# Where the softmax weights and the value sums live, and when a pair's stages run, in four graph layers on sparse neighbour lists

## The chip, the core and the metric

One core of a Trainium2 chip runs the whole program in one launch. TensorE (PE) multiplies matrices into PSUM, VectorE (DVE) and ScalarE (ACT) do elementwise work and reductions, GpSimd (POOL) and SyncE (SP) here mostly start DMA transfers. Each engine takes its instructions strictly in the order of its own list and waits at semaphores that other engines raise. The metric is the time of one execution on the device in microseconds (us); smaller is better.

## The reference

```python
x: (3327, 256) float32;  adj: (3327, 3327), about 0.24% ones, and the diagonal
def transformer(x, adj, ...):               # layers 0, 2 and 3 of the reference
    q, k, v = layer_norm(x, g1, be1) @ w_qkv     # 8 heads of 32
    scores  = where(adj != 0, q k^T / sqrt(32), -inf)
    x = x + softmax(scores) v @ w_proj + b_proj
    return x + gelu(layer_norm(x, g2, be2) @ w1 + b1) @ w2 + b2   # 256 -> 1024 -> 256
def gat(x, adj, ...):                       # layer 1 of the reference
    h = x @ Wt.T + bt;  s = leaky_relu(h @ Wa.T + ba)
    w = softmax(where(adj > 0, s, -9e15)) @ h
    return gamma * norm(x + w @ Wp.T + bp) + beta
x = transformer(x); x = gat(x); x = transformer(x); x = transformer(x)
```

## The kernel before

The kernel first turns the adjacency into lists of at most 24 neighbours for each node and sorts the nodes by their number of neighbours, into 26 tiles of 128 (up to about 275 us in the profile; a branch for denser graphs is not taken). The three transformer layers, called layer 0, 1 and 2 here (`layer0` to `layer2` in the code), then run as one software pipeline each. Layer 0 also computes the projection `gat_tile` for the layer that follows it, layer 1 the queries, keys and values of layer 2 (`qkv_turn`, `qk0`, `v0`, `qk1`, `v1`, `scatter`, `store_own`), and layer 2 stores the output (`store`).

**Edges.** A tile with c neighbour slots is cut into *duos*: duo 0 is the node itself, each further duo holds two slots (the last one may hold one). For every duo GpSimd gathers the neighbours' rows from HBM into a ring in SBUF, five duos ahead (L1339). VectorE multiplies them with the query (`scores_of`, L1202) and reduces over each head (`sums_of`, L1208). When all scores of a tile are there, three small steps subtract the largest (`softmax`, L1219, L1225, L1229), ScalarE takes the exponentials (`weigh`, L1137) and writes them into **PSUM**, bank `ps_q[t % 2]`. VectorE reads them there as weights: it multiplies the value rows (`values_of`, L1240), adds the two slots of the duo (L1249), and sums the weights (`denominator`, L1256). TensorE adds up the duos of a tile with identity matmuls (`gather_up`, L1061) in the one bank `ps_a`. At the tile's `end` VectorE divides the sum by the denominator (`normal_out`, L1271) and so frees `ps_a` for the next tile.

**Order.** `edge_steps` writes out one list of steps for all engines: `scores`, `values`, `softmax` and `end` of tiles, one duo a step. Within tile t's part stand three scores of t, then the values of t-1 mixed with the other scores of t, the softmax of t, and the `end` of tile t-2 inserted at place 2. So `gather_up` of the first duo of t-1 waits until t-2 has been divided.

**Stages of a pair.** Two tiles form a pair g. From the step after its second `end` a pair runs through dense stages at *ticks*; ten ticks are the steps up to the next pair's second `end`, some 26 steps, so that tick 10 of a pair is tick 0 of the next. All engines take the stages of a step after the step itself, and of two pairs the older first. TensorE: `turn_att` (transpose the attention), `project` (with the bias as a first matmul), `turn`, `up0` to `up3` (the 1024 hidden units in four parts), `down0` to `down3`. ScalarE evicts `turn_att` and `turn` (L1144, L294 and L295) and takes the gelu of each `up` (L1158). VectorE adds the projection to x (`norm`, L1290), takes statistics, scales (`normalise`, L262), and adds the second half (`residual`, L1301). GpSimd takes the reciprocal deviation (`deviation`).

`project`, `up0` and `up2` share PSUM bank `w0`; `up1` and `up3` share `w1`; `v0`, `v1` and the downs share `o1`. Each use waits until the use before it has been read (`w0_free` and so on). Exp and gelu are in different tables of ScalarE: before each change stands a table load. The transposed attention `attT` is the same buffer as the transposed input of the feed-forward part, `h2T`.

Between the ends of two pairs of layer 2 the steps are, for tiles of about equal size (s: scores, v: values, X: softmax, E: end; the older pair's stages carry -1):

```
E s[down0-1,turn_att] v v[project] s v v[down1-1,norm] s v[down2-1,deviation] s X s[down3-1] s E
  s[residual-1,normalise] v v[turn] v s v[up0,up1] v v s X s[up2,up3] s
```

Of the kernel before, what the change touches and what calls it, by code (L numbers as in the profile page):

```python
# [29 lines left out]
AHEAD = 5  # L30

# [59 lines left out]
def graph_layers(nc, x_d, adj_d, by_target_d, layers_d, gat_d, out_d, n_real):  # L91
# [33 lines left out]
    with ExitStack() as top:  # L125
# [37 lines left out]
        attT = h2T  # L163
# [21 lines left out]
        for name in (  # L185
# [8 lines left out]
                "variance_0", "variance_1", "rstd_0", "rstd_1", "xn", "t_full", "t_free", "w0_full", "w0_free", "w1_full", "w1_free", "o0_full", "o0_free", "v_full", "o1_free",  # L194
# [9 lines left out]
        def bank_of(stage):  # L204
# [11 lines left out]
            if stage in ("v0", "v1", "down0"):  # L216
                return ("o1",)
# [81 lines left out]

        def qkv_pe(pe, phase, n, stage, g):  # L300
# [5 lines left out]
            bank, c0, c1 = ("o0", 0, 2 * D) if stage[0] == "q" else ("o1", 2 * D, 3 * D)  # L306
# [5 lines left out]
            for k in range(KD):  # L312
                m = pe.matmul(ps_o[:, c0 // 512, 0:c1 - c0], h1T[:, k, i * P:(i + 1) * P], w_qkv[:, k, c0:c1],  # L313
                              start=(k == 0), stop=(k == KD - 1))
            m.then_inc(S["o0_full" if bank == "o0" else "v_full"], 1)

        def qkv_act(act, phase, n, stage, g):
# [18 lines left out]
            else:  # L336
                act.wait_ge(S["v_full"], n * T + t + 1)
                act.activation(kv_st[:, i, D:2 * D], ps_o[:, 1, 0:D], ACT.Copy).then_inc(S["o1_free"], 1)  # L338

        def qkv_sync(sync, phase, stage, g):  # L340
# [5 lines left out]
            sync.wait_ge(S["o1_free"], uses.no("o1", phase, stage, g))  # L346
# [3 lines left out]
        def store_own(sync, phase, g):  # L350

            for i in range(2):
                t = 2 * g + i
                sync.wait_ge(S["o0_free"], uses.no("o0", phase, f"qk{i}", g))
                sync.wait_ge(S["o1_free"], uses.no("o1", phase, f"v{i}", g))
                sync.dma_start(own_d[t * P:(t + 1) * P, :], kv_st[:, i, :]).then_inc(S[f"own_stored_{i}"], 16)

        def scatter_kv(pool, phase, g, table):

            for i in range(2):  # L360
                t = 2 * g + i
                pool.wait_ge(S["o0_free"], uses.no("o0", phase, f"qk{i}", g))
                pool.wait_ge(S["o1_free"], uses.no("o1", phase, f"v{i}", g))
# [512 lines left out]
        def edge_steps():  # L876

            steps, ended = [], None
            for t in range(T + 1):
# [11 lines left out]
                if t >= 2:  # L891
                    mixed.insert(2, ("end", t - 2, 0))
# [29 lines left out]
        def transformer_layer(L, table, next_table):  # L922
# [6 lines left out]
            with ExitStack() as ph:  # L929
                prod = sbuf("query_times_key", [P, 2, 2, D], F32, ph)  # L930
# [800 lines left out]
```

## Time and profile before

| | us |
|---|---|
| median of 3 runs | 1978.05 (1970.67 to 1979.26) |
| the profiled execution, its own time | 1971.87 |
| its span, first to last instruction | 1970.1 |
| TensorE, busy | 1439.9 (73%) |
| VectorE, busy | 1383.7 (70%) |
| GpSimd, busy | 1016.0 (52%) |
| ScalarE, busy | 599.6 (30%) |
| TensorE's mean granted clock | 0.858 |

The times above are of whole executions; all shares and waits come from the profiled one, which lies near the low end of the runs. Busy time is an average over stages with different limits: what a change is worth is read from the stage it touches. A matmul in float32 shows as two records of half the length. The clock column is the granted clock of TensorE as a share of its full 2.4 GHz, and 0.50 is its lower level, 1.2 GHz.

### The profile page before, as it was taken

Reading aid. Unit: us, or ns where it says so; the run is one execution under the profiler, and the core shown is the slowest. Engines: PE = TensorE matmul, PEld = TensorE weight load, DVE = VectorE, ACT = ScalarE, POOL = GpSimd, SP = SyncE. Lnnn points to the kernel's source line nnn. Section 1 sums busy time; section 2 is a strip of 40 time slices with the busy share of each in tenths; the row PEclk is TensorE's granted clock in tenths of the full one; section 3 lists DMA queues with packets and bytes.
Section 4 is the critical chain, followed back from the end, with each engine's and each line's share of the span. In section 5 each row is a group of like instructions: output and inputs, shape, how many; then the busy total and the mean of one; then the engine's idle time right before and its main releaser. Section 6 shows DMA issues by size and latency. Waiting matters only on the chain. (4 is left out here: it accounts for less than half of the span.)

```text
span 1970.1 us, 21580 instructions
## 1 busy us (share of the span) xinstructions
PE 1439.9 (73%) x6500; PEld 1066.2 (54%) x6500; DVE 1383.7 (70%) x3649; ACT 599.6 (30%) x1081; POOL 1016.0 (52%) x1167
## 2 busy tenths in 40 slices
PE   4777305988788885879358887889872689688866
PEld 2445102766676675845236665666651367566655
DVE  6888438888988725277398877877613988898860
ACT  4656100432344221124104332343320133143321
POOL 1000456776667444067575666666215565756661
PEclk9899655989898987979759998999995699898978
DMA  9999346666656353024565656665216555855530
GB/s 357 366 369 339 118 124 183 196 186 181 194 162 192 117 184 116 17 97 170 204 224 159 210 171 198 200 186 190 81 54 231 187 177 154 213 180 170 160 111 11
DMA packets 139502, 351.67 MB, mean 179 GB/s; under 512 B 32452, under 2 KB 63432, under 8 KB 136040
## 3 DMA queue, kind: packets, MB, share of 16 engines
q0 software_dynamic: 68336, 224.68, 37.9%
q1 hardware_dynamic: 65816, 121.83, 17.4%
q10 hardware_dynamic: 5216, 3.58, 0.6%
q8 instruction: 59, 0.97, 0.2%
q14 instruction: 75, 0.61, 0.1%
HBM read 286.59 MB, written 63.41 MB: 178 GB/s over the span
## 5 line engine op out<-in xcount | busy, mean ns | idle before, releaser
L1061 PE MATMUL ps_a<-edges_or_adjacency,identity_f 128*128 128x256 f32 x882 | 318.7, 477 | 333.1 <-DVE edges_or_adjacency L1240 236.0
L1339 POOL DMA_INDIRECT edges_or_adjacency<-node_rows,neighbour_rows x462 | 472.9, 1024 | 145.2 <-issue 132.7
L1061 PEld LDWEIGHTS ps_a<-edges_or_adjacency,identity_f 128*128 128x128 f32 x882 | 176.7, 226 | 426.9 <-DVE edges_or_adjacency L1240 252.9
L1202 DVE TENSOR_TENSOR query_times_key<-edges_or_adjacency 128x512 f32<-128x512 f32 (+1 forms) x441 | 270.1, 617 | 88.9 <-DMA edges_or_adjacency<-own_rows_by_place 43.5
L1095 PE MATMUL ps_w<-ff_input_transposed,w_and_w 128*128 128x256 f32 x1248 | 313.8, 409 | 8.4 <-ACT ff_input_transposed L295 8.4
L1107 PE MATMUL ps_o<-w_and_w,ff_hidden 128*128 128x256 f32 x1248 | 290.7, 384 | 0.0
L1095 PEld LDWEIGHTS ps_w<-ff_input_transposed,w_and_w 128*128 128x128 f32 x1248 | 259.0, 210 | 52.4 <-ACT ff_input_transposed L295 11.3
L1339 POOL DMA_INDIRECT edges_or_adjacency<-keys_and_values,neighbours x231 | 236.5, 1024 | 73.5 <-issue 69.9
L1240 DVE TENSOR_TENSOR edges_or_adjacency<-edges_or_adjacency,ps_q 128x512 f32<-128x512 f32 (+1 forms) x441 | 267.5, 607 | 7.3 <-ACT ps_q L1137 6.4
L1208 DVE TENSOR_REDUCE edge_scores<-query_times_key 128x16 f32<-128x512 f32 (+1 forms) x441 | 268.4, 610 | 2.6
L313 PE MATMUL ps_o<-w_qkv,qkv_input_transposed 128*128 128x512 f32 (+1 forms) x624 | 241.7, 525 | 28.9 <-issue 20.5
L1107 PEld LDWEIGHTS ps_o<-w_and_w,ff_hidden 128*128 128x128 f32 x1248 | 235.8, 191 | 40.1 <-issue 9.0
L271 POOL TENSOR_SCALAR reciprocal_deviation<-mean_and_variance 128x2 f32<-128x2 f32 x91 | 24.2, 266 | 392.2 <-DVE mean_and_variance L245 384.5
L313 PEld LDWEIGHTS ps_o<-w_qkv,qkv_input_transposed 128*128 128x128 f32 x624 | 118.4, 202 | 112.2 <-issue 106.2
L1158 ACT ACTIVATE ff_hidden<-ps_w,bias_and_norm_columns 128x256 f32<-128x256 f32 x312 | 128.0, 472 | 151.6 <-PE ps_w L1095 151.2
L1137 ACT ACTIVATE ps_q<-exponents 128x72 f32<-128x72 f32 (+4 forms) x78 | 18.7, 240 | 437.4 <-DVE exponents L1229 437.1
L1249 DVE TENSOR_TENSOR edges_or_adjacency<-edges_or_adjacency 128x256 f32<-128x256 f32 x330 | 139.8, 424 | 9.3
L1290 DVE TENSOR_TENSOR x_nodes<-ps_w,x_nodes 128x512 f32<-128x512 f32 x39 | 27.0, 691 | 119.4 <-PE ps_w L1078 119.4
L294 ACT ACTIVATE ff_input_transposed<-ps_t,bias_and_norm_columns 128x256 f32<-128x256 f32 x39 | 21.9, 562 | 252.8 <-PE ps_t L289 252.8
L541 DVE MAX8 edges_or_adjacency<-ps_q 128x8 f32<-128x256 f32 x171 | 67.6, 423 | 35.8 <-PE ps_q L491 24.4
L365 POOL DMA_INDIRECT node_rows<-kvq_to_store,half_row_of_place x26 | 26.8, 1032 | 123.0 <-ACT kvq_to_store L338 105.7
L334 ACT ACTIVATE kvq_to_store<-ps_o 128x256 f32<-128x256 f32 x78 | 30.0, 384 | 189.7 <-PE ps_o L313 163.9
(174 smaller groups left out, 1915.1 us busy)
## 6 DMA issues: line engine op xcount, KB each, us to landing
edges_or_adjacency<-adj_by_target_tile SPq DMA_DIRECT2D x26, 1664.0 KB, 10.7
own_rows_by_place<-kvq_to_store SPq DMA_DIRECT2D x52, 384.0 KB, 2.3
edges_or_adjacency<-own_rows_by_place SPq DMA_DIRECT2D x52, 384.0 KB, 4.4
adj_transposed<-edges_or_adjacency SPq DMA_DIRECT2D x6, 1664.0 KB, 13.7
node_rows<-kvq_to_store SPq DMA_DIRECT2D x26, 384.0 KB, 7.2
edges_or_adjacency<-node_rows,neighbour_rows POOLq DMA_INDIRECT x462, 3.8
w_and_w<-L_w SPq DMA_DIRECT2D x6, 1024.0 KB, 8.4
edges_or_adjacency<-keys_and_values,neighbours POOLq DMA_INDIRECT x231, 3.7
```

The source lines that it names most:

```text
L313: m = pe.matmul(ps_o[:, c0 // 512, 0:c1 - c0], h1T[:, k, i * P:(i + 1) * P], w_qkv[:, k, c0:c1], start=(k == 0), stop=(k == KD - 1))
L334: act.activation(kv_st[:, i, 2 * D:3 * D], ps_o[:, 0, 0:D], ACT.Copy)
L541: d = dve.max(cand[:, t, 8 * (k + half):8 * (k + half) + 8], fill_banks[f % 4][:, half * SEGMENT:(half + 1) * SEGMENT])
L1061: pe.matmul(ps_a[:, 0:D], identf[:], ring[:, k % RING, 0, D:2 * D], start=(j == 0), stop=(j == duos[t] - 1)).then_inc(S["spread"], 1)
L1095: m = pe.matmul(ps_w[:, c % 2, j * 2 * P:(j + 1) * 2 * P], w_1[:, k, f * P:(f + 1) * P], h2T[:, k, :], start=(k == 0), stop=(k == KD - 1))
L1107: m = pe.matmul(ps_o[:, 1, i * D:(i + 1) * D], ffh[:, f, i * P:(i + 1) * P], w_2[:, f, :], start=False, stop=(i == 1 and f == KF - 1))
L1158: a = act.activation(ffh[:, f, :], src, ACT.Gelu_apprx_tanh, bias=cols[:, cb1 + f:cb1 + f + 1])
L1202: dve.tensor_tensor(prod[:, k % 2, 0:n, :], ring[:, k % RING, 0:n, 0:D], q, ALU.mult).then_inc(S["product"], 1)
L1208: dve.tensor_reduce(score[:, t % 2, first_slot(j) * HEADS:(first_slot(j) + n) * HEADS], prod[:, k % 2, 0:n, :].rearrange("p i (h c) -> p ( ...
L1240: last = dve.tensor_tensor(v, v, w.unsqueeze(3).to_broadcast([P, n, HEADS, HD]), ALU.mult)
L1249: last = dve.tensor_tensor(of[:, 0, :], of[:, 0, :], of[:, 1, :], ALU.add)
L1339: pool.indirect_dma_start(ring[:, k % RING, i, :], None, kv_d[table], bass.IndirectOffsetOnAxis(ap=nbr_kv[table][:, t, c:c + 1], axis=0)). ...
```

## The change

The exponentials go back into the SBUF tile `expo` in place of `ps_q`, and VectorE reads its weights there. The sums of tile t go to `ps_q[t % 2]`, so two tiles alternate and `gather_up` waits only for the end of tile t-2. The values `v0` and `v1` get a bank count of their own, `v`: in layer 1 the bank is `ps_a`, elsewhere still `ps_o[:, 1]`. `attT` is a tile of its own. The `end` of tile t-2 stands at place 5 instead of 2. All three layers now use 18 ticks per pair (15, 16 and 15 before), with the stages at new ticks.

```diff
+END_AT = 5
-        attT = h2T
-            if stage in ("v0", "v1", "down0"):
+            if stage in ("v0", "v1"):
+                return ("v",)
+            if stage == "down0":
                 return ("o1",)
+        def v_bank(phase):
+            return ps_a[:] if phase == "layer1" else ps_o[:, 1, :]
@@ qkv_pe, qkv_act, qkv_sync, store_own, scatter_kv: o1_free of the values becomes v_free
-            bank, c0, c1 = ("o0", 0, 2 * D) if stage[0] == "q" else ("o1", 2 * D, 3 * D)
+            bank, c0, c1 = ("o0", 0, 2 * D) if stage[0] == "q" else ("v", 2 * D, 3 * D)
+            into = ps_o[:, 0, :] if bank == "o0" else v_bank(phase)
@@ edge_steps
-                    mixed.insert(2, ("end", t - 2, 0))
+                    mixed.insert(min(END_AT, len(mixed)), ("end", t - 2, 0))
@@ transformer_layer
+                attT = sbuf("attention_transposed", [P, KD, 2 * P], F32, ph)
-                first_down, lag = (13, 16) if L == 1 else (10, 15)
-                mlp = [(0, "turn_att"), (1, "project"), (2, "norm"), (3, "deviation"), (5, "normalise"), (6, "turn"), (7, "up0"), (7, "up1"),
-                       (9, "up2"), (9, "up3"), (first_down, "down0"), (lag - 3, "down1"),
-                       (lag - 2, "down2"), (lag - 1, "down3"), (lag, "residual")]
-                after = {0: [(2, "gat_turn"), (3, "gat_tile0"), (5, "gat_tile1")],
+                lag = 18
+                mlp = [(0, "turn_att"), (1, "project"), (4, "norm"), (5, "deviation"), (7, "normalise"), (8, "turn"), (9, "up0"), (10, "up1"),
+                       (11, "up2"), (12, "up3"), (13, "down0"), (14, "down1"), (15, "down2"), (16, "down3"), (lag, "residual")]
+                after = {0: [(1, "gat_turn"), (2, "gat_tile0"), (3, "gat_tile1")],
                          1: [(0, "qkv_norm"), (1, "qkv_deviation"), (3, "qkv_normalise"), (4, "qkv_turn"), (5, "qk0"), (5, "v0"), (6, "qk1"),
-                             (6, "v1"), (7, "scatter"), (7, "store_own")],
+                             (7, "v1"), (9, "scatter"), (9, "store_own")],
@@ gather_up
-                        if j == 0 and T0 + t >= 1:
-                            pe.wait_ge(S["a_free"], T0 + t)
-                        pe.matmul(ps_a[:, 0:D], identf[:], ring[:, k % RING, 0, D:2 * D], start=(j == 0),
+                        if j == 0 and T0 + t >= 2:
+                            pe.wait_ge(S["a_free"], T0 + t - 1)
+                        pe.matmul(ps_q[:, t % 2, 0:D], identf[:], ring[:, k % RING, 0, D:2 * D], start=(j == 0),
@@ weigh
-                        act.activation(ps_q[:, t % 2, 0:c], expo[:, t % 2, 0:c], ACT.Exp).then_inc(S["weight"], 1)
+                        act.activation(expo[:, t % 2, 0:c], expo[:, t % 2, 0:c], ACT.Exp).then_inc(S["weight"], 1)
@@ ScalarE, turn_att: waits for w0_full of project of g-1; turn: for w1_full of up3 of g-1
@@ softmax
-                        if T0 + t >= 2:
-                            dve.wait_ge(S["weight"], T0 + t - 1)
+                        if t >= 2:
+                            bg.complete(chain_of["sum", t - 2])
@@ values_of, denominator: w = expo[:, t % 2, ...] in place of ps_q[:, t % 2, ...]
@@ normal_out: ps_q[:, i, 0:D] in place of ps_a[:, 0:D]
```

Worked out from `edge_steps` and the ticks, a pair of equal tiles in layer 2 now reads

```
E s[up1-1,turn_att] v v[up2-1,project] s v s[up3-1] X s[down0-1] s s v[down1-1,norm] v E
  v[down2-1,deviation] s v[down3-1] v v v s[normalise] X s[residual-1,turn] s s v[up0] v
```

and for pairs 7 to 9 its beginning is `E v[up1-1,turn_att] s v[up2-1,project] s v s[up3-1] X s[down0-1] s s v[down1-1,norm]`. Layer 0 adds `gat_tile0-2` before `up1-1` and `gat_tile1-2` before `up2-1`; layer 1 adds `qkv_normalise-2` before `up2-1`, `qkv_turn-2` before `up3-1`, `qk0-2, v0-2` before `down0-1`, `qk1-2` before `down1-1` and `v1-2` before `down2-1`.

## Rows read from the trace of the kernel before

**Rows 1.** The page, busy time and share of each engine
```profile
PE 1439.9 (73%) x6500; PEld 1066.2 (54%) x6500; DVE 1383.7 (70%) x3649; ACT 599.6 (30%) x1081; POOL 1016.0 (52%) x1167
```

**Rows 2.** Windows, steady stretch of layers 0, 1 and 2: length; busy us (instructions); clock
```profile
340.00:690.00 350.00, 295.83 (x1268) 233.84 (x1268) 294.19 (x693) 126.32 (x235) 226.67 (x234) 0.90 0.60 176
1020.00:1400.00 380.00, 322.90 (x1296) 243.57 (x1297) 305.91 (x749) 136.90 (x257) 237.95 (x252) 0.93 0.60 184
1560.00:1900.00 340.00, 284.33 (x1150) 221.06 (x1150) 295.44 (x696) 110.22 (x183) 221.76 (x224) 0.90 0.60 175
```

**Rows 3.** VectorE's waits, 275 to 690 us, layer 0: total us, times, longest
```profile
DVE x_nodes L1290 <- PE ps_w L1078: 23.9, 11, 3.9
...
DVE attention_pair L1271 <- PE ps_a L1061: 17.7, 9, 5.1
...
DVE edges_or_adjacency L1240 <- ACT ps_q L1137: 5.7, 7, 1.0
```

**Rows 4.** VectorE's waits, 955 to 1420 us, layer 1
```profile
DVE x_nodes L1290 <- PE ps_w L1078: 45.0, 12, 5.8
...
DVE attention_pair L1271 <- PE ps_a L1061: 14.0, 9, 4.5
...
DVE x_nodes L1301 <- PE ps_o L1107: 10.5, 9, 2.6
```

**Rows 5.** VectorE's waits, 1490 to 1925 us, layer 2
```profile
DVE x_nodes L1290 <- PE ps_w L1078: 23.4, 11, 3.5
...
DVE attention_pair L1271 <- PE ps_a L1061: 16.2, 10, 4.4
```

**Rows 6.** Timeline, one pair of layer 2: start us, us, engine, line, [idle before]
```profile
1820.16 3.62 PE L1095 MATMUL ps_w<-ff_input_transposed,w_and_w 128*128 128x256 f32 x16
...
1824.72 0.68 DVE L1208 TENSOR_REDUCE edge_scores<-query_times_key 128x16 f32<-128x512 f32 x1
...
1825.32 0.68 DVE L1202 TENSOR_TENSOR query_times_key<-edges_or_adjacency 128x512 f32<-128x512 f32 x1
...
1825.86 0.60 PE L289 MATMUL ps_t<-identity_f,attention_pair 128*128 128x128 f32 x4
...
1825.91 0.68 DVE L1240 TENSOR_TENSOR edges_or_adjacency<-edges_or_adjacency,ps_q 128x512 f32<-128x512 f32 x1
...
1826.63 0.42 DVE L1249 TENSOR_TENSOR edges_or_adjacency<-edges_or_adjacency 128x256 f32<-128x256 f32 x1
...
1827.49 1.99 PE L1078 MATMUL ps_w<-w_proj,ff_input_transposed 128*128 128x256 f32 x8
...
1844.12 1.28 ACT L1158 ACT_TABLE_LOAD   x1
...
1847.47 0.84 ACT L1158 ACTIVATE ff_hidden<-ps_w,bias_and_norm_columns 128x256 f32<-128x256 f32 x2 [2.07 <-PE ps_w L1095]
...
1851.35 0.21 ACT L1137 ACTIVATE ps_q<-exponents 128x48 f32<-128x48 f32 x1
```

**Rows 7.** Groups by form, VectorE, 275 to 1970 us: count | busy us, mean ns
```profile
L1202 DVE TENSOR_TENSOR query_times_key<-edges_or_adjacency 128x512 f32<-128x512 f32 x330 | 224.2, 684 | 33.4 <-DMA edges_or_adjacency<-node_rows,neighbour_rows 18.5 <-DMA edges_or_adjacency<-keys_and_values,neighbours 10.9 <-issue 0.8
...
L1240 DVE TENSOR_TENSOR edges_or_adjacency<-edges_or_adjacency,ps_q 128x512 f32<-128x512 f32 x330 | 221.8, 672 | 0.8
...
L1225 DVE TENSOR_REDUCE largest_scores<-exponents 128x8 f32<-128x72 f32 x12 | 3.3, 273 | 0.0
...
L1256 DVE TENSOR_REDUCE denominators<-ps_q 128x8 f32<-128x72 f32 x12 | 2.7, 225 | 0.0
```

**Rows 8.** Windows, 561 to 569 us, columns as in the second group
```profile
561.00:565.00 4.00, 0.85 (x3) 0.30 (x2) 3.97 (x11) 0.00 (x0) 3.09 (x4) 1.00 0.79 252
565.00:569.00 4.00, 3.67 (x11) 2.67 (x12) 3.90 (x8) 1.02 (x2) 2.97 (x4) 0.60 0.71 204
```

**Rows 9.** The page, costliest groups: GpSimd's gathers
```profile
L1339 POOL DMA_INDIRECT edges_or_adjacency<-node_rows,neighbour_rows x462 | 472.9, 1024 | 145.2 <-issue 132.7
```

**Rows 10.** One line, GpSimd's gathers of layers 0 and 2: ns min/median/max
```profile
L1339 POOL DMA_INDIRECT edges_or_adjacency<-node_rows,neighbour_rows x462: 942/947/1482, 272.3 to 1880.9; - x154
```

More of the change, by code:

```diff
@@ L312, in qkv_pe @@
             for k in range(KD):
-                m = pe.matmul(ps_o[:, c0 // 512, 0:c1 - c0], h1T[:, k, i * P:(i + 1) * P], w_qkv[:, k, c0:c1],
+                m = pe.matmul(into[:, 0:c1 - c0], h1T[:, k, i * P:(i + 1) * P], w_qkv[:, k, c0:c1],
                               start=(k == 0), stop=(k == KD - 1))
@@ L337, in qkv_act @@
                 act.wait_ge(S["v_full"], n * T + t + 1)
-                act.activation(kv_st[:, i, D:2 * D], ps_o[:, 1, 0:D], ACT.Copy).then_inc(S["o1_free"], 1)
+                act.activation(kv_st[:, i, D:2 * D], v_bank(phase)[:, 0:D], ACT.Copy).then_inc(S["v_free"], 1)
         def qkv_sync(sync, phase, stage, g):
@@ L345, in qkv_sync @@
             sync.wait_ge(S["o0_free"], uses.no("o0", phase, f"qk{i}", g))
-            sync.wait_ge(S["o1_free"], uses.no("o1", phase, stage, g))
+            sync.wait_ge(S["v_free"], uses.no("v", phase, stage, g))
             sync.dma_start(rows_d[t * P:(t + 1) * P, 0:3 * D], kv_st[:, i, :]).then_inc(S[f"kv_stored_{i}"], 16)
@@ L354, in store_own @@
                 sync.wait_ge(S["o0_free"], uses.no("o0", phase, f"qk{i}", g))
-                sync.wait_ge(S["o1_free"], uses.no("o1", phase, f"v{i}", g))
+                sync.wait_ge(S["v_free"], uses.no("v", phase, f"v{i}", g))
                 sync.dma_start(own_d[t * P:(t + 1) * P, :], kv_st[:, i, :]).then_inc(S[f"own_stored_{i}"], 16)
@@ L362, in scatter_kv @@
                 pool.wait_ge(S["o0_free"], uses.no("o0", phase, f"qk{i}", g))
-                pool.wait_ge(S["o1_free"], uses.no("o1", phase, f"v{i}", g))
+                pool.wait_ge(S["v_free"], uses.no("v", phase, f"v{i}", g))
                 at = bass.IndirectOffsetOnAxis(ap=kv_row[table][:, t:t + 1], axis=0)
@@ L1142, in feed_forward @@
                             if g > 0:
-                                act.wait_ge(S["w1_full"], uses.no("w1", phase, "up3", g - 1))
+                                act.wait_ge(S["w0_full"], uses.no("w0", phase, "project", g - 1))
                             act.activation(attT[:].rearrange("p k n -> p (k n)"), ps_t[:], ACT.Copy).then_inc(S["t_free"], 1)
@@ L1146, in feed_forward @@
                             weights_landed(act)
-                            act.wait_ge(S["w0_full"], uses.no("w0", phase, "project", g))
+                            if g > 0:
+                                act.wait_ge(S["w1_full"], uses.no("w1", phase, "up3", g - 1))
                             scaled_out(act, h2T, cg2, cbe2, uses.no("t", phase, stage, g))
@@ L1254, in denominator @@
                         b, c = t % 2, slots[t] + 1
-                        w = ps_q[:, b, 0:c * HEADS].rearrange("p (c h) -> p h c", h=HEADS)
+                        w = expo[:, b, 0:c * HEADS].rearrange("p (c h) -> p h c", h=HEADS)
                         dve.tensor_reduce(den[:, b, 0, :], w, AX_X, ALU.add).then_inc(vec.sem, vec.one())
```

6 lines of the change are left out of this document (3 added, 3 removed).

## The prediction, made before the change was run

> **What bounds the kernel now.** The page comes first: TensorE is busy 73% of the span and VectorE 70% [rows 1], so no engine is full. The windows show where this matters. In the steady stretches of the three layers VectorE is busy 294 of 350, 306 of 380 and 295 of 340 us, and TensorE 296, 323 and 284 [rows 2]. Two engines at 80 to 87% that wait for each other in turn: a gain must come from their waits. I read VectorE's waits by layer, since every step of the edge list passes through VectorE. It waits for `project` at L1290 for 23.9, 45.0 and 23.4 us, for the last `gather_up` at L1271 for 17.7, 14.0 and 16.2 us, and in layer 1 for the last `down` at L1301 for 10.5 us [rows 3 to 5]. Together that is 150.7 us. For the exponentials (L1240 behind ScalarE) it waits only 5.7 us, in layer 0 [rows 3].
>
> **What the change removes.** The second bank and the later `end` give TensorE some three more steps to finish a tile, a step being 1.1 to 1.2 us of VectorE: a score duo costs 1.19 (from 1824.72 to 1825.91), a value duo 0.72 until the addition plus about 0.34 of the addition's 0.42, so 1.06 [rows 6]. The longest L1271 wait is 5.1 us [rows 3], the mean 1.6 (47.9 us in 28 waits). In the new order only `up0` (1.81, half of the 3.62 for two ups [rows 6]) stands close ahead of an `end`, so I take all 47.9 away. `norm` now stands three ticks after `project`, some eight steps or 9 us, against a longest wait of 5.8 [rows 4]: all 92.3 us of L1290 go. In layer 1 `down3` comes two ticks ahead of `residual`, but TensorE has the query, key and value matmuls of an older pair in between; of the 10.5 us I keep 5. With the 5.7 of L1240, counted anew below, the gross gain is 150.7 + 5.7 - 5 = 151 us. What is late next is the question.
>
> **What it adds: the exponentials queue behind three ups.** ScalarE runs in order. In the old order nothing but the eviction of `turn_att` stands between the pair's second `end` and the next softmax of an odd tile. In the new one stand the gelus of `up1`, `up2` and `up3`, and `project` sits between them on TensorE in bank `w0`, where it must wait for the gelu of `up2` of the same step. I follow one pair of the 7-to-9 type in layer 2, with zero at the start of L1271. TensorE's items: an up 1.81, a transpose group about 0.43 to the next start, `project` 2.15 with its bias (1.99 for eight records [rows 6], less their overlap, plus the bias), a gather of two records about 0.43. ScalarE: gelu 0.84 a pair, table load 1.28, exp 0.21 [rows 6], each some 0.2 after its matmul.
> VectorE goes on at 0.84 and has the first value duo at 2.0. Gather to 2.45, `up1` to 4.25, `turn_att` to 4.7, the second value's gather to 5.1, `up2` to 6.9, its gelu to 7.9, `project` to 10.15, gather to 10.6, `up3` to 12.4, its gelu to 13.4, the table load to 14.7, exp to 14.9. VectorE meanwhile has three value duos (3.2), three score duos of the odd tile, the last with one slot (3.1), three of the next tile (3.1), and the softmax steps (0.6): with 0.84 it stands at 10.9, where `values` needs the weights. It waits 4.0 us. In pairs 1 to 4 `up1` starts right behind `up0` at 1.7, the chain ends at about 14.5, and VectorE stands at 10.8 to 11.4: 3.5 us. Pair 10 has one score more after `up3` (2.8); pair 11 has about 3.5; pairs 0 and 5 (its tile has 24 slots, so the softmax is far off) have none. Per layer: 4 x 3.5 + 4 x 4.0 + 2.8 + 3.5 = 36, say 37. Layer 0 has two small `gat_tile` products ahead of `up3`, about 0.5 each, on 10 pairs: 47. Layer 1 has a transpose more on TensorE (0.43) but 0.75 more work on VectorE: 34. Sum: 118 us. The bounds are 0, if ScalarE got there in time, and 30 x 5.8 = 174, if one up in each chain ran at half clock (1.81 more). I take 118, since each term is a row and the order is fixed.
>
> **TensorE's clock.** From 561 to 565 us TensorE was busy 0.85 of 4 us, and in the next 4 the granted clock was 0.60, so at its lower level for most of it [rows 8]; today that falls on gathers. In the new order TensorE has nothing but a transpose between `down3` and `up0`, about 8 us, and the low level will sometimes fall on an up of the chain. Bounds 0 and 56 (the 174 less the 118); I take 8, as `up0` and the idle time ahead of it absorb most.
>
> **VectorE's own work.** The weights' operand moves to SBUF. L1202 with both inputs in SBUF takes 684 ns, L1240 with one in PSUM 672 [rows 7]: 12 ns x 330 + 4 x 111 is 4.4 us. The strided reduction L1225 from SBUF takes 273 ns, L1256 from PSUM 225 [rows 7], which may be the maximum's or the memory's doing: 0 to 78 x 0.055 = 4.3. I take 9 us in all, bounds 0 and 9. The Trainium skill ("VectorE: DVE Perf Modes", The TRN2 errata) gives a fixed 58 cycles for an SBUF source and 120 for a PSUM source at 0.96 GHz; by that 519 reads would each lose 65 ns, 34 us less, and the sum would be 1908. The two rows of rows 7 speak against it.
>
> **The rest.** `attT` as a tile of its own, `v0`/`v1` apart from the downs, and the wait of `turn` on `up3` instead of `project` remove waits of ScalarE and TensorE that no row shows as large; nothing, as the chains above hold them. SP's queue keeps its own-row loads and only its dense check moves three steps; nothing. GpSimd's `scatter` moves from tick 23 to 27, `deviation` from 3 to 5, each behind gathers that are five duos ahead; nothing, while VectorE's period stays above GpSimd's. The end of each layer gets three ups more after the last `end` (3 x 1.81 = 5.4 each, 16 in all at most), but loses a wait at that end and lets the older pair's downs run beside the last pair's statistics; between -15 and +16 I take -4.
>
> **Sum.** -151 + 118 + 8 + 9 - 4 = -20 us on the profiled execution's own 1971.87: 1952. The runs before have their median 6 us higher, so this is 1% under it; I leave the prediction at 1952. Under 0.5%, some 10 us, is what a measurement of this kernel can't tell from no change (1968 to 1988).
>
> **Rivals.**
> 1. *The exponentials are in time* (0.15). VectorE would lose nothing there: 1952 - 118 - 8 = 1826 at the most, and with half the wait 1890; then GpSimd (below) binds at some pairs, so 1840 to 1915. For it: today the same wait is only 5.7 us. Against it: today no up stands between.
> 2. *The new wait outgrows the old ones* (0.18). It decides at 118 + 20 = 138 us, or 4.6 a pair; above that the kernel is slower. One of the three ups at half clock in each of 30 pairs adds 1.81, 54 us: 1952 - 8 + 54 = 1998; in two of three pairs it is 1980. For it: rows 8, and the 8 us of little work ahead of `up0`. Against it: `up0` itself may take the low level.
> 3. *GpSimd's gathers become the bound* (0.07). They take 947 ns in the median but 1024 on the mean, up to 1482 [rows 9, 10]. In this trace the long ones lie beside L1202. If L1240 with both inputs in SBUF does the same, 693 gathers x 77 ns = 53 us of GpSimd's time come again. Its busy time is 227 of 350 us [rows 2] with 0.3 between gathers, about 83% used, so this costs VectorE 0 unless the period falls by over 10%; then up to 53: 2005. The Trainium skill ("GPSIMD Engine Reference", Specifications) says that GpSimd's SBUF interfaces contend with VectorE instructions that have two SBUF inputs; by it the long gathers are explained, and the sum is the same until GpSimd binds.
> 4. *The multiplies get shorter with no operand in PSUM* (0.03). If the 0.72 us from L1240 to its addition fell to the 0.59 between L1202 and the next instruction [rows 6], 330 duos would save 43 us, and 9 us would not be added: 1900. Against it: L1202 itself takes no less than L1240 [rows 7], and the 0.72 holds the wait for L1240's own end. The errata section named above is the rule that would have it so.
> 5. *Nothing changes* (0.15): the waits only move, 1968 to 1988, the new 138 for the old 138.
>
> **How the numbers follow.** The forecast, 1930 to 1968, has 0.42. Faster by over 0.5%: 0.42 + 0.15 + 0.03 = 0.60. The same: 0.15 and 0.05 of rival 2: 0.20. Slower: 0.13 of rival 2 and 0.07 of rival 3: 0.20. The range, 1892 to 1996, holds the forecast, rivals 4 and 5, most of rival 2 and the upper part of rival 1. The chain's prices, 118 with bounds 0 and 174, make most of it; the likeliest case alone has 1930 to 1968.
>
> **What would show it.** In the waits after: L1290 and L1271 near nothing, and L1240 behind ScalarE's exponential at 35 to 50 us a layer, in waits of 2.5 to 5. In the timeline: `project` some 1.1 us behind `up2`, a load of the exp table right behind the gelu of `up3`. Groups: weights' multiply at 684 ns, denominators at 225 to 280. Windows: the clock at 0.50 near `up0`. Wrong would be a wait of over 20 us left at L1290 (then TensorE's lag is larger than the eight steps), an exponentials' wait under 50 or over 160 us, or VectorE waiting for gathers (L1202 behind DMA) for over 60 us.

## The result

| | us |
|---|---|
| before, median of 19 runs | 1971.85 (1962.7 to 1979.26) |
| after, median of 19 runs | 1982.27 (1975.39 to 1989.87) |
| ratio after to before | 1.0055, 95% interval 1.004 to 1.0071 |
| the profiled execution after, its own time and its span | 1978.89, 1977.1 |

The change makes the kernel 0.55% slower. The forecast was 1% faster.

**The profile after.** The page first, the row that answers to [rows 1]:

```profile
PE 1420.0 (72%) x6500; PEld 1047.9 (53%) x6500; DVE 1385.6 (70%) x3649; ACT 529.1 (27%) x1027; POOL 1046.7 (53%) x1167
```

VectorE does the same work in the same time (1385.6 against 1383.7). ScalarE loads its tables less often. The waits must tell. VectorE's waits after, 275 to 690 us (layer 0): total us, times, longest, for [rows 3].

```profile
DVE edges_or_adjacency L1247 <- ACT exponents L1143: 48.3, 9, 7.6
DVE query_times_key L1209 <- DMA edges_or_adjacency<-node_rows,neighbour_rows: 16.5, 10, 4.1
...
DVE x_nodes L1297 <- PE ps_w L1084: 0.5, 1, 0.5
```

The same for 955 to 1420 us (layer 1), for [rows 4], and for 1490 to 1925 us (layer 2), for [rows 5]:

```profile
DVE edges_or_adjacency L1247 <- ACT exponents L1143: 46.7, 11, 7.1
...
DVE query_times_key L1209 <- DMA edges_or_adjacency<-keys_and_values,neighbours: 15.9, 9, 4.7
DVE x_nodes L1308 <- PE ps_o L1113: 12.0, 8, 2.5
```

```profile
DVE edges_or_adjacency L1247 <- ACT exponents L1143: 43.9, 10, 7.3
...
DVE query_times_key L1209 <- DMA edges_or_adjacency<-node_rows,neighbour_rows: 14.1, 8, 2.9
...
DVE x_nodes L1297 <- PE ps_w L1084: 2.2, 1, 2.2
```

L1247 is the old L1240 (values times weights), L1297 the old L1290 (`norm`), L1308 the old L1301 (`residual`), L1278 the old L1271 (`normal_out`). The waits at `norm` and at the ends are gone; in their place stands one wait for the exponentials per pair, up to 7.6 us. Taken from the first to the last second `end` of each layer, the stretches are 386.4, 417.2 and 378.3 us before and 392.0, 411.4 and 385.4 after: +6.9 together, against +7.0 for the whole span. So the loss is in the steady part. The sums of VectorE's listed waits in these stretches, in us:

| VectorE waits for | before | after | |
|---|---|---|---|
| `project`, at `norm` | 92.3 | 3.2 | -89.1 |
| the last `gather_up`, at `end` | 53.7 | 2.9 | -50.8 |
| `down3`, at `residual` | 10.5 | 14.7 | +4.2 |
| the exponentials | 6.3 | 141.6 | +135.3 |
| gathered rows | 6.8 | 21.5 | +14.7 |
| the deviation | 16.0 | 18.2 | +2.2 |
| sum | | | +16.5 |

Of these 16.5, 9.6 are not seen in the length. Most of it is work that now lies outside the stretches: VectorE takes 2284 instructions in them for 2307 before and is busy 960.1 us for 968.4.

**One pair after**, layer 2, the type that the prediction walked through. The timeline: start us, us, engine, line, [idle before].

```profile
1805.48 0.70 PE L1067 MATMUL ps_q<-edges_or_adjacency,identity_f 128*128 128x256 f32 x2 [2.92 <-DVE edges_or_adjacency L1247]
1806.01 3.44 PE L1101 MATMUL ps_w<-ff_input_transposed,w_and_w 128*128 128x256 f32 x8
...
1807.48 0.41 DVE L1278 TENSOR_TENSOR attention_pair<-ps_q,denominators 128x256 f32<-128x256 f32 x1
...
1810.04 1.89 PE L1101 MATMUL ps_w<-ff_input_transposed,w_and_w 128*128 128x256 f32 x8
...
1814.56 0.84 ACT L1165 ACTIVATE ff_hidden<-ps_w,bias_and_norm_columns 128x256 f32<-128x256 f32 x2 [1.27 <-PE ps_w L1101]
...
1815.66 0.37 PE L1081 MATMUL ps_w<-bias_rows_in_three_parts,three_rows_of_ones 3*128 3x512 bf16 x1 [1.13 <-ACT ff_hidden L1165]
...
1816.27 0.25 DVE L1236 TENSOR_TENSOR exponents<-exponents,largest_scores 128x96 f32<-128x96 f32 x1
...
1820.15 0.84 ACT L1165 ACTIVATE ff_hidden<-ps_w,bias_and_norm_columns 128x256 f32<-128x256 f32 x2 [4.75 <-PE ps_w L1101]
...
1821.01 1.28 ACT L1143 ACT_TABLE_LOAD   x1
1822.30 0.28 ACT L1143 ACTIVATE exponents<-exponents 128x96 f32<-128x96 f32 x1
1822.62 0.42 DVE L1247 TENSOR_TENSOR edges_or_adjacency<-edges_or_adjacency,exponents 128x256 f32<-128x256 f32 x1 [4.88 <-ACT exponents L1143]
```

The softmax is ready for ScalarE at 1816.5, but the exponential starts at 1822.30, behind the gelu of `up3` and a table load. Counted from L1278's start the weights come at 15.1 us (forecast 14.9), and VectorE arrives at 10.3 (10.9). `up0` takes 3.44 us, nearly twice the 1.89 of the next up. In the windows the granted clock is 0.51 there (1.2 GHz) and 1.00 (2.4 GHz) for the next one; TensorE had stood idle for 2.92 us right ahead. Length; busy us (instructions); clock:

```profile
1806.10:1809.30 3.20, 3.20 (x9) 2.13 (x7) 2.80 (x8) 0.21 (x1) 2.38 (x3) 0.51 0.74 209
1810.20:1811.80 1.60, 1.60 (x10) 1.35 (x9) 1.56 (x4) 0.13 (x1) 1.30 (x2) 1.00 0.89 302
```

### The profile page after: what moved, and what is told of

Read it like the earlier page. It is cut to its first block and busy times, and to the rows that moved or that the text cites. A ratio compares the mean times of both kernels' runs of the same rounds, so it can differ in the third digit from the quotient of the medians.

```text
span 1977.1 us, 21458 instructions
## 1 busy us (share of the span) xinstructions
PE 1420.0 (72%) x6500; PEld 1047.9 (53%) x6500; DVE 1385.6 (70%) x3649; ACT 529.1 (27%) x1027; POOL 1046.7 (53%) x1167
## 5 line engine op out<-in xcount | busy, mean ns | idle before, releaser
L1346 POOL DMA_INDIRECT edges_or_adjacency<-node_rows,neighbour_rows x462 | 484.1, 1048 | 144.7 <-issue 136.1
L1067 PE MATMUL ps_q<-edges_or_adjacency,identity_f 128*128 128x256 f32 x882 | 307.4, 453 | 348.3 <-DVE edges_or_adjacency L1247 249.4
L1067 PEld LDWEIGHTS ps_q<-edges_or_adjacency,identity_f 128*128 128x128 f32 x882 | 170.1, 215 | 443.8 <-DVE edges_or_adjacency L1247 271.8
L1247 DVE TENSOR_TENSOR edges_or_adjacency<-edges_or_adjacency,exponents 128x512 f32<-128x512 f32 (+1 forms) x441 | 271.2, 615 | 142.5 <-ACT exponents L1143 141.6
L1209 DVE TENSOR_TENSOR query_times_key<-edges_or_adjacency 128x512 f32<-128x512 f32 (+1 forms) x441 | 272.0, 618 | 104.4 <-DMA edges_or_adjacency<-own_rows_by_place 43.8
L1101 PE MATMUL ps_w<-ff_input_transposed,w_and_w 128*128 128x256 f32 x1248 | 330.4, 414 | 15.1 <-ACT ff_input_transposed L297 15.1
L1346 POOL DMA_INDIRECT edges_or_adjacency<-keys_and_values,neighbours x231 | 244.0, 1056 | 73.9 <-issue 68.6
L319 PE MATMUL ps_o<-w_qkv,qkv_input_transposed 128*128 128x512 f32 (+1 forms) x520 | 217.2, 550 | 30.6 <-ACT qkv_input_transposed L297 15.5
L319 PEld LDWEIGHTS ps_o<-w_qkv,qkv_input_transposed 128*128 128x128 f32 x520 | 97.8, 202 | 99.1 <-issue 94.2
L1143 ACT ACTIVATE exponents<-exponents 128x72 f32<-128x72 f32 (+4 forms) x78 | 21.0, 269 | 482.9 <-DVE exponents L1236 482.5
L1308 DVE TENSOR_TENSOR x_nodes<-ps_o,x_nodes 128x512 f32<-128x512 f32 x39 | 26.8, 686 | 84.3 <-PE ps_o L1113 84.3
L522 ACT ACTIVATE edges_or_adjacency<-edges_or_adjacency 128x3328 fp8e4<-128x3328 int32 x26 | 77.3, 2978 | 23.5 <-issue 13.3
L275 POOL TENSOR_TENSOR reciprocal_deviation<-reciprocal_deviation,minus_half 128x2 f32<-128x2 f32 x91 | 78.9, 867 | 7.6
L1084 PE MATMUL ps_w<-w_proj,attention_transposed 128*128 128x256 f32 x312 | 82.0, 408 | 0.0
```

What stands on the lines that cost most here:

```text
L275: pool.tensor_tensor(nw_2[:, of, 0, :], nw_2[:, of, 0, :], minus_half[:], ALU.pow).then_inc(S[f"rstd_{of}"], 1)
L319: m = pe.matmul(into[:, 0:c1 - c0], h1T[:, k, i * P:(i + 1) * P], w_qkv[:, k, c0:c1], start=(k == 0), stop=(k == KD - 1))
L1067: pe.matmul(ps_q[:, t % 2, 0:D], identf[:], ring[:, k % RING, 0, D:2 * D], start=(j == 0), stop=(j == duos[t] - 1)).then_inc(S["spread"], 1)
L1084: m = pe.matmul(ps_w[:, 0, i * D:(i + 1) * D], attT[:, k, i * P:(i + 1) * P], w_proj[:, k, :], start=False, stop=(i == 1 and k == KD - 1))
L1101: m = pe.matmul(ps_w[:, c % 2, j * 2 * P:(j + 1) * 2 * P], w_1[:, k, f * P:(f + 1) * P], h2T[:, k, :], start=(k == 0), stop=(k == KD - 1))
L1209: dve.tensor_tensor(prod[:, k % 2, 0:n, :], ring[:, k % RING, 0:n, 0:D], q, ALU.mult).then_inc(S["product"], 1)
```

## The experiments

Each ratio is to the kernel before on the same chip, with its 95% interval. "Waits" are sums over the three stretches between the ends.

**1. Which part of the change does it?** `buffers_only` has the new buffers, the old ticks and `END_AT = 2`; `buffers_end5` adds only the later end.

```diff
-END_AT = 5                                     # buffers_only alone
+END_AT = 2                                     # buffers_only alone
-lag = 18
-mlp = [(0, "turn_att"), (1, "project"), (4, "norm"), (5, "deviation"), (7, "normalise"),
...
+first_down, lag = (13, 16) if L == 1 else (10, 15)
+mlp = [(0, "turn_att"), (1, "project"), (2, "norm"), (3, "deviation"), (5, "normalise"),
...
```

> The buffers of the change (weights in SBUF, two banks for the sums, a tile for the turned attention, a bank count for the values) with the stages' ticks and the end's place of the kernel before. Theory (the later end and the ticks do both the good and the harm): within 8 us of the kernel before; the wait at the end of a tile (47.9 us) stays, since the end stands where it stood; 0 to 9 us more of VectorE's own work. Rival (the SBUF operand slows VectorE and GpSimd): 10 to 30 us slower than before, with VectorE's waits for gathers up from 29 us by 10 or more.

> As the kernel with the buffers alone, and the end of a tile at place 5 instead of 2; the ticks of before. Theory: the 47.9 us of waits at the end of a tile go, most of them; the projection comes as late as before, so the wait for it stays near 92 us or takes over up to half of the 48; 10 to 45 us faster than before. Rival (VectorE waits for TensorE's work as a whole, wherever it waits): no faster than the kernel with the buffers alone, by 5 us, as the 48 us turn up at the projection.

`buffers_only`: 1972.39 us, ratio 1.0005 (0.9989 to 1.0021). Its waits are nearly the old ones: 91.1 at `norm`, 43.8 at the ends (53.7 before), 7.1 for the exponentials. The new buffers by themselves, the second PSUM bank among them, give no time. `buffers_end5`: 2053.82 us, ratio 1.0406 (1.0374 to 1.0437). Neither theory had a slower kernel. The waits at the ends fall to 9.5, but those for the exponentials are 91.1, in 53 waits for 78 tiles, and those at `norm` 118.6. Layer 0, for 275 to 690 us:

```profile
DVE edges_or_adjacency L1248 <- ACT exponents L1144: 35.0, 17, 5.1
DVE x_nodes L1298 <- PE ps_w L1085: 31.1, 9, 6.1
```

The ticks count from the second `end`. Moving it by three steps moves every stage of the pair three steps nearer to the softmax, which stays where it is. That the later end, added to the buffers, costs 4% is the first sign of the cause.

**2. The later end taken back in the changed kernel.**

```diff
-END_AT = 5
+END_AT = 2
```

> The changed kernel with the end of a tile at place 2 of the next tile's steps, as before the change, in place of 5: buffers, ticks and everything else as changed. The ticks count from the second end, so the chain of ups, project and exponentials starts three steps earlier, while the softmax and the first values that need its weights stay where they are. Theory A (what the change lost is the nearness of its chain to the softmax): VectorE has 3.2 to 3.5 us more before it needs the weights, the sum of the exponentials' waits falls from 142 to 30 to 60, the waits for the last gather_up at the ends return with less than 20 us because of the second bank, and the time is 1885 to 1925. Theory B (the later end is what removed the waits at the ends, the second bank alone does not): these return with 40 us or more, as they have 44 us in buffers_only, and the time is 1930 to 1960.

1886.43 us (1880.89 to 1888.07), ratio 0.9551 (0.9531 to 0.9572). The waits for the exponentials are 25.0, 19.7 of them in layer 1; those at the ends 2.4, less than theory A allowed. The stages of a pair, three steps earlier against the softmax, in layer 2:

```profile
1721.50 3.72 PE L1101 MATMUL ps_w<-ff_input_transposed,w_and_w 128*128 128x256 f32 x16 [1.19 <-ACT ff_input_transposed L297]
...
1723.12 0.42 DVE L1278 TENSOR_TENSOR attention_pair<-ps_q,denominators 128x256 f32<-128x256 f32 x1
...
1733.87 0.84 ACT L1165 ACTIVATE ff_hidden<-ps_w,bias_and_norm_columns 128x256 f32<-128x256 f32 x2 [5.18 <-PE ps_w L1101]
...
1734.73 1.28 ACT L1143 ACT_TABLE_LOAD   x1
...
1736.67 0.24 DVE L1236 TENSOR_TENSOR exponents<-exponents,largest_scores 128x96 f32<-128x96 f32 x1
...
1736.95 0.28 ACT L1143 ACTIVATE exponents<-exponents 128x96 f32<-128x96 f32 x1 [0.94 <-DVE exponents L1236]
...
1738.45 0.39 DVE L1247 TENSOR_TENSOR edges_or_adjacency<-edges_or_adjacency,exponents 128x256 f32<-128x256 f32 x1
```

ScalarE is done with gelu and table at 12.9 us after L1278's start and now waits 0.94 us for VectorE's own L1236; VectorE takes the weights at 15.3 us in place of 10.3, without a wait. Two things changed: VectorE has 5.0 us more work in between, and the chain is 1.9 shorter, because `up0` and `up1` run together at full speed ahead of the end (16 records in 3.72 us). `up0` runs at half clock ahead of three ends alone, the first of each layer, where it did ahead of 20 in the changed kernel, so a part of the gain may go by the clock (experiment 6). The four kernels make a table of ratios:

| | end at place 2 | end at place 5 |
|---|---|---|
| old ticks | 1.0005 | 1.0406 |
| new ticks | 0.9551 | 1.0055 |

Under either ticks the later end costs 4 to 5 points, and at either place the new ticks gain 3.5 to 4.5. The cell at the lower left is the fastest kernel of the study.

**3. The chain cut at its end.** `exp_before_gelu`: ScalarE takes the gelu of `up3` after the next exponentials. `exp_before_two` holds back the eviction of `qkv_turn` in layer 1 too, at most until `qk0`.

```diff
 weigh(t)
+while late:
+    feed_forward(*late.pop(0))
...
-    feed_forward(stage, g)
+    if stage == "up3" and u < step_of["softmax", T - 1, 0]:   # exp_before_two: stage in ("up3", "qkv_turn")
+        late.append((stage, g))
+    else:
+        feed_forward(stage, g)
```

> The changed kernel with one edit on ScalarE's list alone: the gelu of up3 is taken behind the next softmax's exponentials instead of ahead of them; TensorE's and VectorE's lists stay. Theory (the exponentials are late because they queue behind the gelu of up3, which waits for TensorE): the wait at the values' multiply falls from 141.6 us to under 40, since the exponentials are then ready some 0.5 us after VectorE wants them, and the time falls by 60 to 110 us, less what the gathers give back; waits for gathers (46.5 us now) grow to 60 or 80. Rival (VectorE and TensorE are bound by each other anyway and the wait only moves): the time stays within 10 us and the waits turn up again at the projection or the residual, L1297 and L1308 of the changed kernel.

1908.01 us (1905.89 to 1912.14), ratio 0.9681 (0.9659 to 0.9702). The waits for the exponentials are 33.8, so the queue in ScalarE is the mechanism; 48.3 now stand at `residual`. The waits for gathered rows were expected to grow and did not (21.3 within the layers for 21.5). Of the 33.8, 29.1 are in layer 1:

```profile
DVE edges_or_adjacency L1253 <- ACT exponents L1143: 29.1, 11, 4.8
```

> exp_before_gelu (1908 us) with one thing more: in layer 1 ScalarE also takes the eviction of qkv_turn of the older pair after the exponentials that follow. Theory A (the 29 us of waits for exponentials that were left in layer 1 come from that eviction, which stands behind up3's turn on TensorE): they fall below 12 us, and the time is 1893 to 1902. Theory B (they come from something else, or the held eviction makes the query and key matmuls late, which stand ahead of the downs): layer 1 keeps its length of 408 us between its first and last end within 4 us, and the time stays at 1904 to 1912.

1904.94 us, ratio 0.9658 (0.9641 to 0.9674): no different from its parent. The waits for the exponentials in layer 1 fall to 5.7, as theory A has it, but those at `residual` rise from 28.8 to 53.2, and layer 1 keeps its 408 us (408.1 and 408.4), as theory B has it. In layer 1 VectorE then waits for TensorE's downs, which stand behind the matmuls that need the held eviction.

**4. The chain cut at its front and in its middle.** Two kernels that only move ticks of the changed one, and one that joins the first with `exp_before_gelu`.

```diff
 ups_earlier:  -(10, "up1"), (11, "up2"), (12, "up3")   +(9, "up1"), (10, "up2"), (11, "up3")
 up3_first:    -(12, "up3")                             +(11, "up3")
```

> The changed kernel with up1 at tick 9 in place of 10, up2 at tick 10 in place of 11 and up3 at 11 in place of 12, all else as it is. Between the second end and the first values of the odd tile only up2 and up3 are then left. Theory A (the wait for exponentials is the length of the chain behind that end): the chain is shorter by one up (1.8 us) and the wait of project for the gelu (1.1 us), the sum of the exponentials' waits falls from 142 to 60 to 80, some 10 to 20 us of it come back as waits at the ends (normal_out for the last gather_up, since two ups now stand ahead of the second end), and the time is 1925 to 1950. Theory B (TensorE as a whole is late, and the place of the ups only names the wait): the waits for the ends take all of it, and the time stays at 1975 to 1988.

1907.42 us, ratio 0.9661 (0.9639 to 0.9684), better than theory A: the waits for the exponentials are 50.3, and none came back at the ends (2.8).

> The changed kernel with up3 at tick 11 in place of 12, so that TensorE takes it in the same step as up2 and project, ahead of project; nothing else is moved. Theory A (project stands in the chain in front of up3 and costs 1.8 us of matmuls and 1.1 us of waiting for the gelu of up2, and one value's gather of 0.4 goes behind up3 too): each exponentials' wait is about 3.3 us shorter, their sum falls from 142 to 40 to 60, and the time is 1890 to 1915, if no more than 10 us comes back at norm, which waits for project. Theory B (ScalarE's own work sets the chain): the sum stays above 110, the time above 1955.

1919.0 us, ratio 0.9715 (0.9693 to 0.9738): near theory A, a little short of it. The waits for the exponentials are 61.1, 37.4 of them in layer 1, and those at `norm` only 5.5, though `project` now comes behind `up3`. So `project` in front of `up3` was worth 80 us of the 141.6.

> exp_before_gelu (1908 us) and ups_earlier (1907 us) in one kernel. Each took most of the exponentials' waits away by itself; what is left is 34 us in the one and 50 in the other, 29 and 28 of it in layer 1. Theory A (what is left in the two is cut by the other edit): the sum of the waits falls below 15 us and the time is 1880 to 1898. Theory B (both have come to the next limit, TensorE's lateness at residual and GpSimd's gathers): the time stays at 1900 to 1910 and the waits at L1308's line (residual behind down3) are above 100 us.

1897.79 us, ratio 0.9608 (0.9583 to 0.9633). The time is at theory A's upper end, but the waits for the exponentials are 27.8, not under 15: in layers 0 and 2 they are 1.3, in layer 1 still 26.5. Neither theory had that; the two edits don't help each other in layer 1.

**5. The table load.** The gelu is replaced by adding the bias, so this kernel leaves the gelu out of the computation.

```diff
-a = act.activation(ffh[:, f, :], src, ACT.Gelu_apprx_tanh, bias=...)
+a = act.activation(ffh[:, f, :], src, ACT.Identity, bias=...)
```

> The changed kernel with the gelu replaced by adding the bias alone: the gelu is left out of the computation, and with it the two table loads of each pair of exponentials and gelus. Theory A (the table load of 1.28 us stands in the chain project, up3, gelu, table load, exponentials): each of the 30 exponentials' waits is about 1.3 us shorter, their sum falls from 142 to about 105, and the time from 1982 to about 1944. Theory B (ScalarE has time to load the table while it waits for up3, or TensorE is as late for another reason): the sum of the waits stays above 130 and the time above 1970.

1954.54 us, ratio 0.9912 (0.989 to 0.9935). The waits fall by 39.1 to 102.5, 1.3 us for each pair, as theory A has it; the time is 10 us above its 1944, and 12.3 of the 39.1 come back at `residual` in layer 1. Each wait gets shorter by the 1.28 us of one load, no more. The Trainium skill ("ScalarE: Activation LUTs", What ACT_TABLE_LOAD costs) gives 1283 ns for the load, with which the rows agree, and a drain of some 1380 ns beside it; in the timeline of the pair above the load starts 0.02 us after the gelus end and the exponential 0.01 us after the load, so none is seen.

**6. TensorE's clock.** Unused matmuls keep TensorE busy ahead of `up0`.

```diff
+if L != 1 and g > 0 and stage in ("normalise", "turn"):     # filled_less: 1 <= g <= 4
+    for _ in range(6 if stage == "normalise" else 4):       # filled_less: 3 and 1
+        pe.matmul(ps_a[:, 0:D], identf[:], w_proj[:, 0, :], start=True, stop=True)
```

> The changed kernel, in which TensorE also takes six float32 matmuls (128x256) at the tick of normalise and four at the tick of turn, for pairs 1 and later of layers 0 and 2. Their result goes to a bank that is free in these layers and is not used: this kernel has work added and leaves nothing out. Theory A (the ups of the chain run at half clock because TensorE has had little to do since down3): up0 takes 1.8 us again in place of 3.4, the mean granted clock rises from 0.87 to 0.91 or more, each exponentials' wait of pairs 1 to 4 falls by about 1.6 us, those of layers 0 and 2 (48 and 44 us) to 30 to 38, and the time falls by 10 to 25 us from 1982, to 1957 to 1972. Theory B (the half-speed up is hidden by idle time ahead of it, the chain is set by ScalarE): the clock rises, the waits for exponentials stay within 4 us of 92 in the two layers, and the time is 1982 or more, by up to 10 us for the added matmuls.

1987.01 us, ratio 1.0076 (1.0056 to 1.0095), clock 0.884 for 0.873. `up0` takes 1.89 us again, yet the waits stay at 93.5 in the two layers. In a pair of layer 0 the added matmuls delayed the start of `up0` by 1.0 us against the `end`, so its 1.6 us became 0.66 of wait. Theory B's numbers, but for a reason of the experiment itself.

> The changed kernel with three unused float32 matmuls (128x256) on TensorE at the tick of normalise and one at the tick of turn, for pairs 1 to 4 of layers 0 and 2 alone: work is added, nothing is left out. In filled_gap the larger filling brought up0 back to full speed and yet delayed its start by 1.0 us, so its gain was lost. Theory A (the half-speed up0 costs its 1.6 us in each of these 8 pairs when nothing is delayed): each of their exponentials' waits is 1 to 1.6 us shorter than in the changed kernel, 8 to 13 us in all, and the time is 1969 to 1976. Theory B (so small a filling doesn't keep the clock up, or up0's speed is hidden): waits within 0.3 us of the changed kernel's, time 1980 to 1985.

1977.5 us, ratio 1.0027 (1.001 to 1.0044). The time lies 5 us below the changed kernel's, with intervals that overlap. In layer 0 the waits behind the ends of pairs 2 and 3 fall from 7.61 and 7.11 to 5.98 and 5.42, 1.6 to 1.7 each; in layer 2 they fall by 2.1 and 0.8. The other waits could not fall by it: the wait behind pair 1's end hangs on the `up0` of pair 0, which had no filling; ahead of pair 4's end `up0` was at half clock in spite of it in both layers; and ahead of pair 5's it had been at full clock already. Pair 3's end (pair 2's `up0`) in the changed kernel, and then in `filled_less`:

```profile
420.20 3.45 PE L1101 MATMUL ps_w<-ff_input_transposed,w_and_w 128*128 128x256 f32 x8
...
424.44 1.95 PE L1101 MATMUL ps_w<-ff_input_transposed,w_and_w 128*128 128x256 f32 x8
```

```profile
421.35 1.89 PE L1101 MATMUL ps_w<-ff_input_transposed,w_and_w 128*128 128x256 f32 x8
...
423.90 1.95 PE L1101 MATMUL ps_w<-ff_input_transposed,w_and_w 128*128 128x256 f32 x8
```

The step from the start of `up0` to that of `up1` shrinks from 4.24 to 2.55 us, and the wait by 1.69. At this pair the slow `up0` is paid in full; at pairs 7 to 9 of layer 0 it costs little, as `up1` starts 3.2 us after the `end` behind a slow one and 2.9 behind a fast one. The four chains gave 6.3 us. For the others, eight of them in layer 1, no run restores the clock without a delay, so how much the slow `up0` costs in all stays open.

**7. Where the weights lie.** In layer 2 the exponentials go to two PSUM banks that are free there.

```diff
+def weights_of(t):
+    return expo[:, t % 2, :] if L < 2 else ps_a[:] if t % 2 == 0 else ps_o[:, 0, :]
-act.activation(expo[:, t % 2, 0:c], expo[:, t % 2, 0:c], ACT.Exp)
+act.activation(weights_of(t)[:, 0:c], expo[:, t % 2, 0:c], ACT.Exp)
```

> The changed kernel with the weights of layer 2 alone in PSUM, in two banks that layer 2 leaves free; layers 0 and 1 as changed. Theory (the operand's place costs VectorE little, and GpSimd only a longer gather beside it): the layer's multiplies 672 instead of 684 ns, the denominators about 230 instead of 280, GpSimd's gathers in layer 2 shorter by 20 to 30 ns in the mean, and the whole within 5 us of the changed kernel, as the wait for exponentials in layer 2 stays at 40 to 48 us. Rival (the gathers are what costs): the waits for gathers in layer 2 fall from 14.1 to under 8 us and the layer is shorter by 6 us or more.

1979.2 us, ratio 1.0033 (1.0015 to 1.0051). The waits in layer 2 are the changed kernel's: 44.0 for the exponentials, 14.4 for gathered rows. GpSimd's gathers of that layer took 1016 ns on the mean for 1044, the 20 to 30 ns less that were expected, and no wait followed. The operand's place is not the cause.

## Why the prediction was wrong

**Right: what was removed.** 151 us were to go; of the same four waits 142.0 went. `norm` (92.3 forecast, 89.1) and the ends (47.9; 50.8 in the slightly longer stretches) came as forecast. At `residual` in layer 1 I took 5.5 away, and 4.2 were added. (The 28 waits at the ends have a mean of 1.7 us and not of 1.6; nothing hangs on it.)

**Right: what takes their place.** The exponentials behind the gelu of `up3`, `project` behind `up2` with its 1.13 us of waiting, the table load, all stand in the timeline where the prediction put them, and the pair it walked through came within 0.2 us on the chain and 0.6 on VectorE. The cuts of experiments 3, 4 and 5 show that it is this chain: each shortens the wait by about what its link is worth or more.

**Wrong: its size.** The step that failed is the new wait's sum of 118 us; it measured 141.6, beyond the 138 at which rival 2 put the turning point. By layer: 51.0 for 47, 46.7 for 34, 43.9 for 37. With the 8 us that I set apart for the clock, which falls on the same chain, the forecast was 126. Two figures of the walk-through carry the miss.

- Behind the ends of pairs 1 to 4 I let `up1` start at 1.7, right behind an `up0` at full clock. It started at 2.4 to 3.5 in 11 of the 12 chains, 15.6 us late in all, since `up0` ran mostly at half clock and ended up to 2.9 us after the L1278. In layer 0 it started at 1.76 behind pair 4's end, where `up0` was at full clock. These chains ended 17.6 us later than forecast in all.
- Behind the ends of pairs 6 to 9 VectorE arrived at 9.8 to 10.3 us and not at 10.9 (10.5 to 11.2 in layer 1, for 11.65), 9.1 us earlier in all. There the chain ended on the mean at 15.95, 15.5 and 14.9 in the three layers, for 15.9, 15.3 and 14.9.

Together that is 26.7 us more wait, less some 3 at the other pairs. In layer 1 the eviction of `qkv_turn` is not a part of it: in all 11 of its chains from pair 2's on ScalarE stood idle for 0.6 us between that eviction and the gelu of `up3`, as here,

```profile
1088.53 0.56 ACT L297 ACTIVATE qkv_input_transposed<-ps_t,bias_and_norm_columns 128x256 f32<-128x256 f32 x1
...
1089.73 0.84 ACT L1165 ACTIVATE ff_hidden<-ps_w,bias_and_norm_columns 128x256 f32<-128x256 f32 x2 [0.65 <-PE ps_w L1101]
```

so it is the late link only once that gelu is out of the way, as in `exp_before_gelu`.

I had seen the clock, and took 8 us for it from bounds of 0 and 56, as `up0` and the idle time ahead of it would absorb most. Two readings behind that were off. The low level did not fall on gathers alone in the kernel before: there `up0` was at half clock for most of its length in 13 of the 36 pairs that are followed by another, but it ended 2.6 us or more ahead of the `end`; now it is so in 20 of them, across the `end`. And the 8 us with nothing but a transpose between `down3` and `up0` were 4.8 in the pair shown, with gathers in them. Rival 2, 0.18, was the one that came, at +0.5% and not at the +1.3% of one slow up in every pair.

**Wrong: gathers at nothing.** The waits for gathered rows within the layers rose from 6.8 to 21.5. GpSimd's gathers take longer, 1048 and 1056 ns on the mean against 1024 [rows 9]:

```profile
L1346 POOL DMA_INDIRECT edges_or_adjacency<-node_rows,neighbour_rows x462 | 484.1, 1048 | 144.7 <-issue 136.1
...
L1346 POOL DMA_INDIRECT edges_or_adjacency<-keys_and_values,neighbours x231 | 244.0, 1056 | 73.9 <-issue 68.6
```

Rival 3 had the direction and gave it no cost as long as VectorE's period stayed. The waits are there nevertheless, 15 of them of 0.3 to 2.6 us. With the weights back in PSUM in layer 2 the gathers of that layer are 28 ns shorter, which fits the reason that rival 3 gave, but the waits are the same 14. So the longer gather is not what makes them; what does stays open.

**About right: the small terms.** VectorE's multiply rose from 672 to 681 ns and the denominators from 225 to 273 with 72 inputs; forecast 9 us for both, page total +1.9. The errata rule of "VectorE: DVE Perf Modes" in the Trainium skill, by which SBUF operands would have saved 34 us, is not borne out: with the weights in SBUF the multiply took 9 ns more. The rows after, for [rows 7]:

```profile
L1247 DVE TENSOR_TENSOR edges_or_adjacency<-edges_or_adjacency,exponents 128x512 f32<-128x512 f32 x330 | 224.8, 681 | 0.9
...
L1263 DVE TENSOR_REDUCE denominators<-exponents 128x8 f32<-128x72 f32 x12 | 3.3, 273 | 0.0
```

**The ledger** in waits: forecast -151 + 118 = -33; measured +16.5. The 49.5 between them are 23.6 from the exponentials, 14.7 from the gathers, 9.4 from what was removed less, and 2.2 from the deviation, to rounding. The exponentials alone would have left a small gain (-33 + 23.6); with the gathers, put at nothing, it is a loss.

**What was not asked.** I took the later `end` for part of the cure and priced the chain behind it as given. It was the cost: it bought nothing at the ends that the ticks had not bought already (2.4 us of waits are left there with the end at place 2), and it moved every stage three steps nearer to the softmax. With the slow `up0` that came with it, that is 5.0 points of the time before (ratio 1.0055 to 0.9551), and the runs don't part the clock's share from the rest.

## What to carry to other kernels

When a plan hangs on an anchor, moving the anchor moves everything that hangs on it against everything that doesn't: price that shift before the wait that it is meant to cure. Two large terms of opposite sign need their sizes to within their difference; here 20% on one of them took most of the gain, and a term put at nothing took the rest. Before a queue that runs in order, look for what stands just ahead of its most awaited instruction: here one gelu taken after the exponentials, or one `up` ahead of `project`, gave over 3% against the changed kernel.

## What the runs showed of the hardware

- Half clock at `up0` came in 8 pairs of layer 2 of the changed kernel, after 2.9 us of idle time in the one shown, though TensorE had been busy 6.84 of the 10 us before, at a granted clock of 1.00. Small amounts of unused matmuls (six and two records around the transpose) kept `up0` at 1.89 us in the pair at 390 us of `filled_less`, but not ahead of pair 4's end. Matmuls at half clock cost time only where the chain that is waited for runs through them: 13 slow `up0` before the change ended ahead of the `end`, and in the changed kernel four waits fell by 0.8 to 2.1 us when it was at full clock.
- A table load does not wait for the instruction that it serves: in `end_at_2` it is over 0.94 us before the exponential's input is ready, and its 1.28 us are free.
- In the fastest kernel the waits for gathered rows are the largest, by little: 26.4 us in `end_at_2` within the layers against 6.8 before, beside 25.8 for the deviation and 25.0 for the exponentials, with GpSimd's gathers at 1097 and 1068 ns on the mean.
